# Graph attention with layernorm on one core: TensorE's order of scores, V and attention within a graph

## What was changed

In every graph from the third of a unit on, `attend(E - 1)` now stands between `right(E)` and `left(E)`; before, that was so for the very last graph alone. The second graph of a unit keeps the order right, left, attend, and the first one follows the products. The instructions and their waits are the same.

```diff
                     if e >= 2:
                         pe.wait_ge(v_lo_done, E - 1)
                     right(E)
-                    if E == ELEMENTS - 1:
-
+                    if e >= 2:
                         attend(E - 1)
                         left(E)
                     else:
+
                         left(E)
                         attend(E - 1)
             attend_last()
```

## The computation

```python
output = einsum('bni,io->bno', x, weight)          # V
q = einsum('bni,io->bno', x, wq)
k = einsum('bni,io->bno', x, wk)
alpha = einsum('bno,bmo->bnm', q, k)               # scores
alpha = maximum(alpha, 0) * (adj != 0)
alpha = softmax(alpha, axis=1)
out = layernorm(x + einsum('bnm,bmo->bno', alpha, output))
```

## Where the time went without the edit

| | |
|---|---|
| median of 3 runs | 871.83 us (871.22 to 871.95) |
| time of the profiled execution | 872.06 us |
| its span in the trace | 869.9 us |
| TensorE matmul busy | 863.3 us, 99%, 4909 matmuls |
| VectorE, ScalarE, GpSimd busy | 70%, 57%, 75% |
| granted TensorE clock | 1.00 in every full stretch, 0.97 in the last 72 us |
| waits of TensorE matmuls longer than noise | 1.2 us in all, once, at the start |
| wait of the weight load of L533 for v_lo, near the end | 0.3 us |

### One profiled run, no edit

How to read it: one execution, slowest core, us unless ns; L and a number is a source line. 1 busy time by engine, 2 the same in 40 slices (tenths; PEclk the granted TensorE clock), 3 DMA queues, 4 the chain that set the end, 5 groups by cost and what they waited for, 6 DMA issues and landing times.

```text
span 869.9 us, 13912 instructions
## 1 busy us (share of the span) xinstructions
PE 863.3 (99%) x4909; PEld 788.1 (91%) x4909; DVE 605.1 (70%) x1593; ACT 495.8 (57%) x948; POOL 649.0 (75%) x481
## 2 busy tenths in 40 slices
PE   9999999999999999999999999999999999999997
PEld 6989899898998989999898998989989899998997
DVE  5866757677676776767767676776767667677686
ACT  5755746556465554655647465564655546556453
POOL 4998877878778778787778778787787887877531
PEclk9999999999999999999999999999999999999999
DMA  8242625336152351624426253361524516244141
GB/s 317 74 154 74 216 75 164 104 106 210 49 183 84 124 192 50 214 92 124 152 83 208 75 170 98 107 208 49 188 80 128 187 59 207 100 127 140 37 146 49
DMA packets 47013, 113.10 MB, mean 130 GB/s; under 512 B 5216, under 2 KB 5472, under 8 KB 42720
## 3 DMA queue, kind: packets, MB, share of 16 engines
q1 hardware_dynamic: 46944, 112.22, 39.7%
HBM read 78.64 MB, written 33.55 MB: 129 GB/s over the span
## 4 chain that ended last, share of the span: by engine, by line
PE 99%; DVE 0%; issue 0%; POOLq 0%; POOL 0%; DVEq 0%
PE vs_psum L472 30%; PE vs_psum L488 21%; PE vs_psum L463 19%; PE q_psum L463 15%; PE out_psum L505 3%; PE out_psum L500 3%; PE out_psum L508 3%; PE vs_psum L398 1%; PE q_psum L385 0%; PE out_psum L385 0%; PE out_psum L503 0%; PE vs_psum L374 0%; PE q_psum L378 0%; PE out_psum L378 0%; DVE stats L968 0%
## 5 line engine op out<-in xcount | busy, mean ns | idle before, releaser
L741 POOL TENSOR_TENSOR x_lo<-xT_raw,x_hi 128x1024 fp32r<-128x1024 f32 x61 | 145.9, 2402 | 82.1 <-ACT x_hi L574 61.9
L772 POOL TENSOR_TENSOR t_lo<-t_sum,t_hi 128x1024 fp32r<-128x1024 f32 x62 | 148.1, 2400 | 37.9 <-ACT t_hi L582 37.9
L630 ACT ACTIVATE x_rows<-x_rows,shift,rstd 128x512 f32<-128x512 f32 x126 | 102.8, 817 | 126.1 <-DVE shift L982 126.0
L472 PE MATMUL vs_psum<-moving_hi,x_hi 128*128 128x384 f32 x512 | 171.7, 335 | 0.0
L472 PE MATMUL vs_psum<-moving_lo,x_hi 128*128 128x384 f32 x512 | 171.5, 335 | 0.0
L472 PE MATMUL vs_psum<-moving_hi,x_lo 128*128 128x384 f32 x512 | 171.4, 335 | 0.0
L778 POOL TENSOR_TENSOR moving_lo<-tmp,moving_hi 128x512 fp32r<-128x512 f32 (+1 forms) x96 | 119.1, 1263 | 40.1 <-ACT moving_hi L595 40.1
L488 PE MATMUL vs_psum<-moving_hi,x_lo 128*128 128x256 f32 x512 | 144.5, 282 | 0.0
L488 PE MATMUL vs_psum<-moving_lo,x_hi 128*128 128x256 f32 x512 | 144.3, 282 | 0.0
L488 PE MATMUL vs_psum<-moving_hi,x_hi 128*128 128x256 f32 x512 | 143.6, 281 | 0.0
L595 ACT ACTIVATE moving_hi<-tmp 128x512 fp32r<-128x512 f32 (+1 forms) x128 | 77.6, 609 | 75.3 <-DVE tmp L883 74.9
(11 more groups left out here) (138 smaller groups left out, 1993.0 us busy)
## 6 DMA issues: line engine op xcount, KB each, us to landing
xT_raw<-xT SPq DMA_DIRECT2D x32, 1024.0 KB, 5.5
x_rows<-rows SPq DMA_DIRECT2D x128, 256.0 KB, 3.7
y_rows<-x_rows SPq DMA_DIRECT2D x127, 256.0 KB, 2.9
adj<-adjT SPq DMA_DIRECT2D x32, 256.0 KB, 4.2
wqk_raw<-wqkT SPq DMA_DIRECT2D x4, 512.0 KB, 5.1
w_raw<-w SPq DMA_DIRECT2D x1, 1024.0 KB, 12.3
y_rows<-x_rows SPq DMA_DIRECT2D x2, 128.0 KB, 1.9
```

The source lines that it names most:

```text
L472: mm = nc.tensor.matmul(vs_psum[:, E % 2, V0:V0 + LEFT], data[:, slot, i, E % PACK, :], mov[:, i, 0:3, :], start=(n == 0), stop=(n == 3 * ...
L630: nc.scalar.activation(x_rows[:, E % RING, :], x_rows[:, E % RING, :], ACT.Identity, bias=shift[:, c:c + 1], scale=rstd[:, c:c + 1]).then_ ...
L741: nc.gpsimd.tensor_tensor(x_lo[:, g % 3, 2 * part:2 * part + 2, :, :], xT_raw[:, 2 * part:2 * part + 2, :, :], f32(x_hi[:, g % 3, 2 * part ...
L772: nc.gpsimd.tensor_tensor(t_part(t_lo, u, g, 2 * part), t_sum[:, 2 * part:2 * part + 2, :, :], f32(t_part(t_hi, u, g, 2 * part)), ALU.subt ...
```

## Measured

New time over old: 1.0015, so close to no change.

| | before | after |
|---|---|---|
| median | 871.74 us (22 runs, 871.19 to 872.26) | 872.88 us (22 runs, 872.44 to 873.72) |
| ratio, 95% interval | | 1.0015 (1.0009 to 1.0021) |
| time of the profiled execution | 872.06 us | 873.50 us |
| its span | 869.9 us | 871.4 us |

Half a microsecond had been forecast.

A forecast was written before the change was run, and what follows sets the result against it. The prediction took TensorE, busy 99% of the span at full granted clock, to bound the kernel. Zero in the steady stretch plus 0.5 us in the tail took 871.83 to 872.3 us, range 871.3 to 874.2.

The forecast's parts named there:

- the 0.2% that had been given 0.77: Whole kernel: time within 0.2% of before, chance 0.77, against faster 0.04 and slower 0.19.
- The steady stretch loses nothing: 93 of 128 graphs: V 0.70 us later, attention in front 2.08 us earlier; sum zero if nothing comes late.
- The tail loses 0.5 us: Kernel's end: late v_lo delays VectorE's residual, so the last graph's mask starts 0.5 us late, in a chain without gaps.
- The sum, 0 in the steady stretch and 0.5 us in the tail: Whole kernel: 0 + 0.5 us, so 871.83 becomes 872.3 us.
- The way to the other side: Steady stretch: v_lo's wait blocks early weight fetch, or v_lo 0.1 us later; some 0.05 us per graph; no separate chance.
- the margin to the weight load, 0.13 us: Steady stretch: v_lo there 1.52 us after V, its weight load near 1.65; 0.37 us left to the matmul.

## Looking back

### Why the prediction was right on the whole and half of the loss was missed

The prediction said: nothing in the steady stretch, 0.5 us in the tail, 872.3 us in all. Measured were 872.88 us after 871.74 before, within the range of 871.3 to 874.2 and within the 0.2% that had been given 0.77. The range was wide enough to hold a sum that had less than half of the loss.

**The steady stretch loses nothing: right, to 0.2 us.** TensorE is busy without a gap, so a reordering of its matmuls can win nothing, and it loses only where an operand comes late. What could come late was v_lo, the low part of V, which VectorE makes. The prediction reckoned from the rows of before that v_lo is there 1.52 us after V and its weights are loaded at 1.65, and its matmul starts at 1.89. The trace of the changed kernel has 1.51, 1.66 and 1.89. 14 full units went from 738.36 to 738.54 us; 0.01 us for each unit is left over, with no wait behind it, and its cause stays open. With the new order in the full units alone, these 14 units took the same 738.54 us, the last unit's products and the tail were as before, and the kernel took 872.02 us beside 871.54, a ratio of 1.0001 (0.9993 to 1.0010).

**The tail loses 0.5 us: right.** VectorE's list has a residual between the late v_lo and the mask of the last graph; the mask starts late, and so does the last v_lo, for which TensorE had already waited 0.3 us at a weight load and waits 0.8 us now. The stretch from the last unit's first attention to the last matmul went from 10.51 to 10.97 us. Against TensorE the mask came 0.46 us later. With the new order in the last unit alone, that stretch was 10.97 us and the others as before, but for 0.04 us in the first; the whole kernel took 871.85 us beside 871.54, which the scatter of the times doesn't tell from no loss.

**The sum, 0 in the steady stretch and 0.5 us in the tail, is the step that failed.** It left out two more edges, and put them at nothing without a reason. At both, the work of VectorE and ScalarE that leads to what TensorE needs has no gap in which to catch up.

- The products of the last unit: +0.48 us. V of the last graph of the unit in front is summed 0.70 us later, and VectorE splits it 0.62 us later; residual, statistics, shift, normalisation and splits follow in the lists of VectorE and ScalarE, and the sum that TensorE's product in q_psum needs comes behind them. TensorE waits once, at 845.79. With the new order in the single graph ahead of these products, the stretch took 44.21 us where it takes 43.72 with the old order and 44.20 with the whole change. That the same delay costs nothing in a full unit fits the width of the products: they have 512 columns there, and in the full unit ahead VectorE is done early enough to wait 1.36 us for TensorE's product; in the last unit they have 256. No run tested the width by itself.
- The first unit: +0.20 us. Here it is not a later V that costs. VectorE and ScalarE still have splits of x to do (two of 1.5 to 1.7 us on VectorE), so that v_lo of the second and the third graph ran late in the kernel before as well, and run at the same time now; what moved is the attention that needs it, 2.08 us ahead. v_lo of the third graph ran from 41.63 to 42.32, its weight load and its matmul both started at 42.38, and the next matmul came 0.33 us later, for 0.23. For the second graph the load started 0.06 us ahead of the matmul, and the next one came 0.28 us later. This was read from the trace of the change and not isolated by a run; another kernel with the old order there had 0.12 us in the same stretch, so its size is known to about 0.1 us.

**The main cause of the measured 1.1 to 1.3 us** is thus that V comes 0.70 us later to VectorE's and ScalarE's dense lists at the end of the kernel: 0.48 us at the last unit's products and 0.46 us in the tail make 0.94 of the 1.32 us that the traces show between the same two matmuls. The first unit has about 0.2 us of the rest and the 14 full units 0.18.

**The way to the other side was real, but further off than it looked.** The prediction named a late v_lo, 0.05 us lost in each of 93 graphs, about 877 us. Only 76 of the 93 are as tight as it reckoned: in the third graph of each unit another attention still stands between, 0.70 us more room. With v_lo made some 0.2 us later by an idle memset, the weight load waited in 79 graphs, 13.4 us in all, and the kernel was only 1.4 us slower than with the change alone (874.29 us): a load that starts 0.10 us ahead of its matmul instead of 0.23 delays nothing. With a second idle operation, 0.19 us more, the load and the matmul started together and each tight graph lost 0.18 us: 891.12 us. With the same two operations and the old order the kernel took 872.52 us. So the margin to the weight load, 0.13 us, was not the one that counts; the real one lies between 0.22 us (v_lo at 1.73, free) and 0.41 us (at 1.92, not free). The new order takes nearly all the slack that v_lo had and gives nothing for it.

The trace shows weight loads one matmul ahead of the matmul that uses them, at full width and without a gap in the matmuls (the load of v_lo's matmul at 451.66, with the matmul in front of it at the same time). The Trainium skill agrees with this ("TensorE: Matmul & The Clock Gate", section "Step-by-step: what each phase is for"): it says that TensorE pulls a weight load ahead of matmuls in flight while the matmuls keep the order of the program. The runs put a number to when that stops helping: with 0.10 us of lead the next matmul came in its usual 0.23 us, with 0.06 us of lead in 0.28, and with none in 0.33.

The granted clock was 1.00 (2.4 GHz) in every full stretch of 72 us of both kernels, and plays no part.

### What to carry to other kernels

Where one engine is busy without a gap, a reordering of its work can gain only at the ends; what it can lose is found by asking, for each result that now comes later or is needed earlier, which lists it stands in and whether each of these lists has a gap before the busy engine needs its output. Do that for every stage with another ratio of work (the first unit, the shortened last one, the tail), not for the steady stretch and one end: here the new order cost 0.18 us in 14 full units together, 0.48 us at the products of a unit of half the size, and 0.46 us in the tail. And an order that costs nothing can still have spent the slack: two small idle operations ahead of v_lo cost under 1 us in the old order and 18.6 us more in the new one.

### What the runs showed of the hardware that had not been expected

A matmul whose weight load could not start ahead of it delayed the next matmul as well: 0.33 us from its start to that of the next, for 0.23 us, so that a v_lo by which the matmul started 0.09 us late cost 0.18 us in each such graph. And a weight load may wait much without any price: 13.4 us of waits of weight loads stood in a trace whose 14 full units were 0.34 us longer.
